# Value product placed ahead of the maxima's products, and self-attention's negated maxima subtracted as rows of 32-row tiles

### What is the reference?

```python
def attn(x, Wq, Wk, Wv):                      # x is layer-normed, (32, 112, 256); H = 16, hd = 16
    q = (x @ Wq.T).reshape(N, S, H, hd).transpose(0, 2, 1, 3)
    k = (x @ Wk.T).reshape(N, S, H, hd).transpose(0, 2, 1, 3)
    v = (x @ Wv.T).reshape(N, S, H, hd).transpose(0, 2, 1, 3)
    energy = jnp.einsum('nhqd,nhkd->nhqk', q, k)
    attn = jax.nn.softmax(energy / jnp.sqrt(jnp.float32(hd)), axis=3)
    out = jnp.einsum('nhql,nhld->nhqd', attn, v)
    return out.transpose(0, 2, 1, 3).reshape(N, S, D)
x = x + attn(layernorm(x)); x = x + xattn(layernorm(x), ctx, mask); x = x + moe(layernorm(x))
```

### What was edited?

The value product `v` moves from behind the third layer norm's turn to the front of `self_max`, and its copy on ScalarE moves with it; the second half of `self_max` moves in front of the turn of the second layer norm. VectorE writes the negated maxima into a 128-column tile `nm`, 4 columns of every 32 in use, the others zero. TensorE turns this tile (`n_turn`), so that row 32r+h holds the negated maxima of tile r's head h over the queries. ScalarE copies the turned tile four times (`neg_expand`), each time scaled by a mask that keeps one row of every 32, and gets `neg_rows` (128 x 4 x 112, bf16). `self_shift` becomes one product per 32-row tile, ones with that tile's rows of `neg_rows`, instead of two products per half. GpSimd's `diag` is gone, and both exponentials wait for one `self_shift`.

```diff
@@ -59,6 +59,7 @@
     f = lambda a: np.ascontiguousarray(a, dtype=np.float32)
     misc = np.zeros((P, 8 + 8 + 28 + 8 + 36 + 36 + T), np.float32)
     misc[:, 0:HT] = p[:, None] % RT // HD == np.arange(HT)[None]
+    misc[:, HQ:2 * HQ] = p[:, None] % RT == np.arange(HQ)[None]
     misc[:, 8:16] = np.arange(E)[None] - E
     misc[:, 16:44] = P * np.arange(28)[None]
     misc[:, 44:52] = REGION * np.arange(E)[None]
...
@@ -97,6 +98,7 @@
         ident = sb("ident", [P, P])
         misc = sb("misc", [P, 124 + T])
         head_of = misc[:, 0:HT]
+        row_of = misc[:, HQ:2 * HQ]
         token = sb("token", [P, B + 1], I32)
         b1 = sb("b1", [P, E, FC])
         small = sb("small", [P, 64])
...
@@ -160,7 +162,7 @@
         mask_rows = carve(P, [S], U8)
         mask_add = carve(P, [S + KT], BF16)
         first_row = carve(P, [2], BF16)
-        nm = carve(T, [H])
+        nm = carve(T, [P // RT, RT])
         nmx = carve(T, [G])
         ctxn = carve(KP, [KT, D])
         xn2 = carve(T, [D])
...
@@ -197,7 +199,7 @@
 
         qexp = [over(P, HT * T).rearrange("p (h t) -> p h t", h=HT) for _ in range(KC)]
         prob = over(T, H * T).rearrange("p (h t) -> p h t", h=H)
-        neg_diag = over(T, H * T // 2).bitcast(BF16).rearrange("p (h t) -> p h t", h=H)
+        neg_rows = over(P, HQ * T // 2).bitcast(BF16).rearrange("p (h t) -> p h t", h=HQ)
         wqk, wv = (over(P, KC * n).rearrange("p (c n) -> p c n", c=KC) for n in (2 * D, D))
 
         probx = sb("probx", [KP, KT, G * T])[:]
...
@@ -246,6 +248,7 @@
         pvx_ps = b5[0:T, 0:G * R].rearrange("p (g r) -> p g r", g=G)
         encT_ps = b5[:, 0:KC * T].rearrange("p (k t) -> p k t", k=KC)
         out_ps = b5[0:T, 0:D]
+        nT_ps = b6[:, 0:T]
         qk_ps = b6[:, 0:4 * T].rearrange("p (k t) -> p k t", k=4)
         v_ps = b6[0:T, 0:D]
         pvT_ps = b5[:, 0:VG * T].rearrange("p (g t) -> p g t", g=VG)
...
@@ -455,7 +458,7 @@
 
             def qk(b):
                 pe.wait_ge(Z["act_xT"], b + 1)
-                pe.wait_ge(Z["act_v"], b)
+                pe.wait_ge(Z["act_neg"], b)
                 for o in range(4):
                     for c in range(KC):
                         mm = pe.matmul(qk_ps[:, o, :], wqk[:, c, P * o:P * o + P], xnT[:, c, :],
...
@@ -523,12 +526,18 @@
                         pe.matmul(V[r // 2][0:T, r % 2, HT * T * o:HT * T * (o + 1)], kT[rows, o, :],
                                   qexp[o][rows, :, :], start=(o == 0), stop=False)
 
-            def self_shift(b, c):
-
-                pe.wait_ge(Z["pool_D"], KC * b + c + 1)
-                for n in range(2):
-                    mm = pe.matmul(V[c][0:T, n, 0:HQ * T], ones[0:T, 0:T],
-                                   neg_diag[:, HC * c + HQ * n:HC * c + HQ * n + HQ, :], start=False, stop=True)
+            def n_turn(b):
+                pe.wait_ge(Z["dve_smax"], KC * (b + 1))
+                pe.wait_ge(Z["act_v"], b + 1)
+                turn(nT_ps, nm.rearrange("p r h -> p (r h)"), T, P).then_inc(Z["pe_nT"], 1)
+
+            def self_shift(b):
+
+                pe.wait_ge(Z["act_neg"], b + 1)
+                for r in range(P // RT):
+                    rows = slice(RT * r, RT * r + RT)
+                    mm = pe.matmul(V[r // 2][0:T, r % 2, 0:HQ * T], ones[rows, 0:T], neg_rows[rows, :, :],
+                                   start=False, stop=True)
                 mm.then_inc(Z["pe_sexp"], 1)
 
             def xs_region(t, n):
...
@@ -658,33 +667,33 @@
                 if L_on:
                     cross_exp_last(L)
                 if S_on:
+                    v(S)
+                if S_on:
                     self_max(S, 0)
+                if S_on:
+                    self_max(S, 1)
                 if C_on:
                     x2_turn(C)
-                if S_on:
-                    self_max(S, 1)
                 if L_on:
                     cross_pv(L, C_on)
                 if S_on:
+                    n_turn(S)
+                if S_on:
                     self_scores(S)
                 if S_on:
-                    self_shift(S, 0)
+                    self_shift(S)
                 if C_on:
                     q_proj(C)
                 if L_on:
                     enc_turn(L)
                 if C_on:
                     k_turn(C)
-                if S_on:
-                    self_shift(S, 1)
                 if L_on:
                     out_proj(L)
                 if C_on:
                     q_turn(C)
                 if R_on:
                     x3_turn(R, C_on)
-                if S_on:
-                    v(S)
                 if R_on:
                     router_logits(R)
                 if N_on:
...
@@ -699,11 +708,11 @@
             spin(24)
             self_max(0, 0)
             self_max(0, 1)
-            spin(36)
+            v(0)
+            spin(20)
+            n_turn(0)
             self_scores(0)
-            self_shift(0, 0)
-            self_shift(0, 1)
-            v(0)
+            self_shift(0)
             x_turn(1)
             pe.wait_ge(Z["weights_ready"], 1)
             iteration(0, L_on=False, R_on=False, Q_on=False)
...
@@ -854,7 +863,7 @@
 
             def kT_copy(b):
                 act.wait_ge(Z["pe_qk"], b + 1)
-                act.wait_ge(Z["pe_sexp"], KC * b)
+                act.wait_ge(Z["pe_sexp"], b)
                 copy(kT[:], qk_ps[:, KC:2 * KC, :]).then_inc(Z["act_kT"], 1)
 
             def v_copy(b):
...
@@ -889,10 +898,17 @@
                 copy(qxT[:, :], qxT_ps).then_inc(Z["act_qT"], 1)
 
             def self_exp(b, c):
-                act.wait_ge(Z["pe_sexp"], KC * b + c + 1)
+                act.wait_ge(Z["pe_sexp"], b + 1)
                 act.wait_ge(Z["pe_pv"], b)
                 act.activation(prob[:, HC * c:HC * c + HC, :].rearrange("p (a h) t -> p a (h t)", a=2),
                                V[c][0:T, :, 0:4 * T], ACT.Exp, scale=HD ** -0.5).then_inc(Z["act_sexp"], 1)
+
+            def neg_expand(b):
+                act.wait_ge(Z["pe_nT"], b + 1)
+                act.wait_ge(Z["pe_sexp"], b)
+                for h in range(HQ):
+                    k = act.activation(neg_rows[:, h, :], nT_ps, ACT.Copy, scale=row_of[:, h:h + 1])
+                k.then_inc(Z["act_neg"], 1)
 
             def x3_copy(b):
                 act.wait_ge(Z["pe_x3T"], b + 1)
...
@@ -945,11 +961,15 @@
                 if L_on:
                     cross_exp(L, (2,))
                 if S_on:
+                    v_copy(S)
+                if S_on:
                     squares(S)
                 if C_on:
                     x2_copy(C)
                 if C_on:
                     ctx_k_copy(C)
+                if S_on:
+                    neg_expand(S)
                 if C_on:
                     ctx_v_copy(C)
                 if S_on:
...
@@ -964,8 +984,6 @@
                     x3_copy(R)
                 if C_on:
                     q_copy(C)
-                if S_on:
-                    v_copy(S)
                 if N_on:
                     x_copy(N)
 
...
@@ -1091,7 +1109,7 @@
             def q_expand(b, c):
 
                 dve.wait_ge(Z["act_kT"], b + 1)
-                dve.wait_ge(Z["pe_sexp"], KC * b)
+                dve.wait_ge(Z["pe_sexp"], b)
                 dve.tensor_tensor(qexp[c], qk_ps[:, c, :].unsqueeze(1).to_broadcast([P, HT, T]),
                                   head_of.unsqueeze(2).to_broadcast([P, HT, T]), ALU.mult)\
                    .then_inc(Z["dve_qexp"], 1)
...
@@ -1117,8 +1135,8 @@
 
             def self_max(b, c):
                 dve.wait_ge(Z["pe_smax"], KC * b + c + 1)
-                dve.wait_ge(Z["pool_D"], KC * b)
-                dve.tensor_reduce(nm[:, HC * c:HC * c + HC].rearrange("p (a h) -> p a h", a=2),
+                dve.wait_ge(Z["pe_nT"], b)
+                dve.tensor_reduce(nm[:, 2 * c:2 * c + 2, 0:HQ],
                                   V[c][0:T, :, 0:4 * T].rearrange("p a (h t) -> p a h t", t=T), AX.X, ALU.max,
                                   negate=True).then_inc(Z["dve_smax"], 1)
 
...
@@ -1266,6 +1284,7 @@
             dve.memset(neghalf[:], -0.5)
             dve.memset(ones_f[:], 1.0)
             dve.memset(mask_add[:, S:S + KT], 0.0)
+            dve.memset(nm, 0.0)
             link(dve.memset(first_row, 0.0))
             dve.memset(first_row[0:1, :], GD ** -0.5)
             dve.memset(mask_rows, 1).then_inc(Z["ones_ready"], 1)
...
@@ -1457,17 +1476,6 @@
                 pool.wait_ge(Z["pool_vc"], b + 1)
                 pool.tensor_tensor(rc[:], ssm[:], neghalf[0:KP, 0:KT], ALU.pow).then_inc(Z["pool_rc"], 1)
 
-            def diag(b):
-
-                pool.wait_ge(Z["pe_sexp"], KC * b)
-                for c in range(KC):
-                    pool.wait_ge(Z["dve_smax"], KC * b + c + 1)
-                    plain(pool)
-                    pool.affine_select(neg_diag[:, HC * c:HC * c + HC, :],
-                                       nm[:, HC * c:HC * c + HC].unsqueeze(2).to_broadcast([T, HC, T]),
```

(8 more changed lines are left out.)

### What did one profiled run look like?

The page is one execution under the profiler, slowest core; times in us unless marked ns, Lnnn a source line. Parts: engine busy times, 40 slices in busy tenths (PEclk is TensorE's granted clock), DMA queues, the critical chain, the costliest instruction groups (busy, mean ns, idle before and its releaser), DMA issues.

```text
span 884.8 us, 26402 instructions
## 1 busy us (share of the span) xinstructions
PE 849.6 (96%) x7885; PEld 728.5 (82%) x7886; DVE 518.1 (59%) x1596; ACT 457.4 (52%) x1318; POOL 348.5 (39%) x495
## 2 busy tenths in 40 slices
PE   7799999999999999999999999988999999999993
PEld 6588888888888888888888888777999999999992
DVE  4567777778777877788778777753222222222221
ACT  2356655665566565656555655532544445555550
POOL 2334434444454345334533443312343444344431
PEclk8899999999999999999999999999999999999997
DMA  6223433343334333322222225242112111111110
GB/s 176 68 76 95 112 94 76 91 112 91 80 88 114 88 90 83 114 61 68 61 62 61 68 66 140 94 153 79 43 51 54 53 54 49 54 51 53 49 49 9
DMA packets 37917, 69.16 MB, mean 78 GB/s; under 512 B 11442, under 2 KB 23201, under 8 KB 37506
## 3 DMA queue, kind: packets, MB, share of 16 engines
q1 hardware_dynamic: 31826, 55.93, 23.9%
q0 software_dynamic: 6064, 12.89, 4.9%
HBM read 57.25 MB, written 12.46 MB: 79 GB/s over the span
## 4 chain that ended last, share of the span: by engine, by line
PE 90%; DVE 2%; issue 2%; DMA 1%; ACT 1%; POOL 0%; ACTq 0%; DVEq 0%; POOLq 0%
PE pair L790 14%; PE bank L800 14%; PE bank L590 9%; PE bank L417 7%; PE bank L461 6%; PE pair L541 5%; PE bank L426 4%; PE pair L523 3%; PE pair L530 3%; PE bank L474 3%; PE bank L603 3%; PE bank L572 3%; PE bank L468 3%; PE pair L545 3%; PE pair L492 2%; PE pair L510 2%
## 5 line engine op out<-in xcount | busy, mean ns | idle before, releaser
L833 ACT ACTIVATE arena<-bank 128x224 f32<-128x224 f32 (+1 forms) x323 | 122.7, 390 | 146.9 <-PE bank L461 46.5
L790 PEld LDWEIGHTS pair<-arena 128*128 128x128 f32 x1120 | 130.4, 192 | 3.1 <-ACT arena L833 1.4
L790 PE MATMUL pair<-arena 128*128 128x128 f32 x1120 | 130.9, 275 | 0.9 <-ACT arena L833 0.9
L800 PE MATMUL bank<-mem,arena 128*128 x560 | 126.9, 380 | 1.6 <-ACT arena L1029 1.5
L800 PEld LDWEIGHTS bank<-mem,arena 128*128 128x128 f32 x560 | 103.7, 190 | 14.8 <-issue 2.2
L1029 ACT ACTIVATE arena<-pair,arena 128x128 f32<-128x128 f32 x280 | 76.0, 382 | 60.0 <-PE bank L800 58.3
L1437 POOL TENSOR_SCALAR arena<-arena 112x1 f32<-112x1 f32 x96 | 19.9, 207 | 191.6 <-DVE arena L1058 189.0
L907 ACT ACTIVATE probx<-pair,arena 125x448 f32<-125x448 f32 x96 | 57.4, 631 | 71.7 <-PE pair L545 71.7
L417 PE MATMUL bank<-ident,arena 112*128 112x112 f32 (+3 forms) x546 | 85.9, 271 | 5.0 <-issue 1.8
L1376 DVE COPY arena<-mem 128x1024 f32 x35 | 24.3, 694 | 112.6 <-PE pair L790 111.7
L590 PE MATMUL bank<-arena,probx 125*112 125x65 f32 x768 | 82.3, 264 | 0.2 <-ACT probx L907 0.2
(11 more groups left out here) (150 smaller groups left out, 1514.4 us busy)
## 6 DMA issues: line engine op xcount, KB each, us to landing
arena<-in_ctx SPq DMA_DIRECT2D x32, 375.0 KB
ctxT<-in_ctxT SPq DMA_DIRECT2D x32, 375.0 KB, 3.0
mem<-in_w SPq DMA_DIRECT2D x20, 512.0 KB, 7.9
mem<-in_w SPq DMA_DIRECT2D x2, 3072.0 KB, 13.5
mem<-in_x SPq DMA_DIRECT2D x32, 112.0 KB, 7.1
x_rows<-arena SPq DMA_DIRECT2D x32, 112.0 KB, 1.9
x_rows<-mem SPq DMA_DIRECT2D x32, 112.0 KB, 2.0
arena<-in_b SPq DMA_DIRECT2D x1, 1024.0 KB, 5.0
```

The lines of the kernel that those rows point to most:

```text
L790: mm = pe.matmul(hT_ps[odd][:, k, :], w1_now[:, c, P * k:P * k + P], xsT[:, c, :], start=(c == 0), stop=(c == KC - 1))
L800: mm = pe.matmul(y_ps, hidT[:, k, :], w2[:, e, FC + k, :], start=(k == 0), stop=(k == FC - 1))
L833: return act.activation(dst, src, ACT.Copy)
```

### What were the times without the change?

| | |
|---|---|
| time, median of 3 runs | 889.33 us (886.94 to 894.19) |
| the profiled execution's own time | 886.52 us |
| its span | 884.8 us |
| busy: PE, PEld, DVE, ACT, POOL | 849.6, 728.5, 518.1, 457.4, 348.5 us |
| PEclk | 0.8 to 0.9 of full speed or more in all but the last slice, mean 0.987 |
| one iteration of the loop (from one start of L474 at 299.94 us to the next at 317.51 us) | 17.57 us |

### What happened to the run time?

New time over old: 1.0168, so slower.

The changed kernel takes 905.33 us (median of 4 runs, 901.49 to 907.12) against 890.33 us for the kernel before (median of 4): ratio 1.0168, 95% interval 1.0132 to 1.0205. It is slower by about 15 us.

The account below looks back on a forecast made before the run. TensorE was taken to bound the loop. Per iteration -0.42 + 0.25 + 0.30 + 0.55 - 0.14 = +0.54 us, over 31 iterations +17 us, cut to +13 us: 902 us, range 882 to 912.

Parts of the forecast that it names:

- Less work on TensorE, and a wait at the output projection behind the lost second shift: Per iteration: shifts save 0.57 us, the turn adds 0.15, net -0.42; output projection waits about 0.30 us for ScalarE's encoding copy.
- Concurrent row tiles: In the new shift: four 32-row products in four row tiles overlap, estimated 0.27 us for the group.
- Wait of the shift for the copies: Between scores and shift: turn, four masked copies and latencies take 1.35 us, scores cover 1.1 us, so 0.25 us wait.
- Wait of the router's product: After the third norm's turn: with the value product moved away, the router's product waits about 0.55 us for ScalarE's copy.
- What the value product hides at the maxima: In front of the maxima, the moved value product hides only some 0.14 us of waiting for an exponential.
- Cutting the sum from 17 to 13 us: Over 31 iterations: the sum of +17 us was lowered to +13 us, as waits may overlap or shrink when ScalarE runs earlier.

### Why the forecast of a slower kernel was right, and where its terms were off

The change costs 0.51 us in each iteration of the loop (17.57 to 18.08 us); times 31 this is 16 us, of 15 us measured. It falls into three parts: +0.44 us for the masked copies, +0.22 us for the order, -0.14 us for the new shift.

- **Main cause: the four masked copies on ScalarE end after the scores, and the shift waits for them.** The turned maxima reach ScalarE as the scores begin; one copy takes 0.35 us, two 0.60 us, four 1.09 us. With nothing to wait for, the shift starts 0.85 us behind the scores; with four copies it starts 1.25 us behind. These copies cost some 13 us of the kernel's time. With fewer of them made, and so with the other heads' maxima left unsubtracted, the changed kernel with one copy took 891.33 us instead of 905.33 us (ratio to the kernel before 1.0019 instead of 1.0168), with two copies 890.88 us (ratio 0.9995). In the old order the same three copies cost as much (ratio 1.0086 against 0.9937). That is 0.43 to 0.44 us per iteration. Before, GpSimd built the diagonals mostly under the cross-attention's value product (314.37 to 316.34 us, the shift at 317.09), and in the steady loop no wait for it is in the list.
- **The second cause: the value product no longer covers ScalarE's copy of the third norm's turned tokens.** The router's product then waits: without the value product 1.34 us would pass between the output projection and the router's product (2.20 less its 0.86), and 1.95 pass. Idle products put into that gap changed no distance. Around the maxima the order saves 0.51 us. Only some 0.20 us of it is a wait for the second exponential, which the value product now covers. 0.31 us comes from the other half of the reordering: the maxima's two halves, in different row tiles, took 0.69 us with a turn between them and take 0.38 us next to each other. With 0.21 us more up to the next value product of the self-attention and 0.09 us less ahead of the scores this nets 0.22 us per iteration. Both moves were in every kernel with the new order, so this split rests on distances of starts and no run isolates it; where the 0.21 and the 0.09 us come from is not shown. With the order put back the changed kernel took 896.64 us (ratio 1.0086); the order alone, in the kernel before, 893.90 us (ratio 1.0041, 1.0007 to 1.0075), though its iteration was 0.26 us longer, which times 31 would be 8 us; that gap is not explained.
- **The saving: one product per tile.** With both costs taken away (old order, one masked copy) the kernel took 884.00 us, ratio 0.9937: 0.14 us per iteration gained. Four products in four row tiles take 0.30 us of TensorE's order, and two over 112 rows took 0.42 us, twice.

The forecast was 902 us, from a sum of +0.54 us per iteration cut down to +13 us. Step by step:

- *Less work on TensorE, and a wait at the output projection behind the lost second shift* (forecast -0.42 + 0.30 = -0.12 us): measured -0.14 us. The two old shifts took 0.84 us and the new one takes 0.30, so 0.54 us were saved (0.57 forecast); the turn adds 0.11 (0.15 forecast). The output projection starts 1.76 us behind the q projection; 1.87 us less the second shift's 0.42 would be 1.45, so 0.31 us of the saving turned into a wait for the copy of the encoding. Two terms that the forecast did not have nearly cancel: the shift starts 0.12 us sooner behind the scores, and the router's product 0.10 us later behind the output projection.
- *Concurrent row tiles*, on which the saving rested: shown by the new shift, four products of 0.39 us each in 0.40 us. "TensorE: Matmul & The Clock Gate" of the Trainium skill, in "Part 3: Packing small matmuls", says that products in distinct 32-row groups run concurrently; the trace agrees with it.
- *Wait of the shift for the copies* (forecast 0.25 us): the right mechanism with the wrong size, and so ranked last of the three waits. It measured 0.40 us, and 0.44 with what hangs on it. The copies' own length was forecast well (1.05 us against 1.09). The step that failed is the cover: the scores were given 1.1 us, near their recorded length of 1.03 us, while the next group can start 0.85 us behind their start, or 1.04 us behind the start of the turn ahead of them. The chain of turn, copies and latencies, forecast at 1.35 us, took 1.25 us from the scores' start and 1.44 us from the turn's. A run's length includes the tail that the next group overlaps.
- *Wait of the router's product* (forecast 0.55 us): 0.61 us, plus 0.21 us behind it that was not forecast.
- *What the value product hides at the maxima* (forecast 0.14 us of waiting for an exponential): some 0.20 us, near the forecast. What the forecast put at nothing is that the same change sets the maxima's two halves side by side, 0.31 us more. Together the other work in this stretch fell from 1.48 to 0.97 us.
- *Cutting the sum from 17 to 13 us* because waits may overlap was not borne out. The waits sit at different places of the iteration and add: 0.0149 for the copies in either order, 0.0082 for the order with one copy or four.

So the total came out near because errors cancelled: the copies cost 0.19 us more than forecast, the order 0.19 us less (0.22 against 0.55 - 0.14 = 0.41). In the order's part the unforeseen gain of the joined maxima (0.31 us) outweighed the unforeseen loss behind the router's product (0.21 us). The closeness of 902 and 905.33 us is luck to that extent; the direction rested on waits that are there.

By the list of waits of the changed kernel the order would be the main cause: it puts 12.1 us to the router's product and 6.0 us to the shift. The runs turned that round: such a list shows neither what a reordering saves elsewhere nor the part of a wait that lies under the modelled end of the group before.

### What carries over to other kernels?

When a helper step moves from an engine that nothing waits for to one in the chain, compare its whole chain (turn, copies, latency) with the distance of starts of the work that covers it, not with that work's length; here two copies were free and four cost 13 us. The chain begins with the turn: in the changed kernel's timeline VectorE has the last maxima at 323.80 us (321.71 + 2.09), but the turn starts at 324.20 us, behind the cross-attention's value product in TensorE's order. An earlier turn might win back part of the wait; no run tried it. A group that is moved to fill one gap uncovers what it filled before: measure both stretches from start to start. Look in each stretch at what else has moved, too: here setting two groups in different row tiles next to each other seems to have saved more than the wait that the moved product covers. Only a kernel with each part of the change alone shows which part pays.

### What did the runs show of the hardware?

- Copies on ScalarE of 128x112 from PSUM: 0.35 us for one, 0.60 for two, 1.09 for four, so 0.25 us for each one more. Back to back they overlap about 0.1 us.
- The step from products over 32 rows to a product over 112 rows took longer than the step to further 32-row products: 0.96 us between the starts of scores and shift in the kernel before, 0.84 to 0.85 us in the kernels that waited for nothing. "TensorEngine Tiling (Array Packing)" of the Trainium skill, in "Tiling Modes", says that changing the tiling mode drains the engine. The 0.11 us agree with it, but no run here isolated the drain.
- Maxima's products of 32 rows in two row tiles each, 8 and 8: 0.34 and 0.35 us from start to start with a turn between them, 0.38 us for all 16 next to each other.
- A list of waits can show half of a wait: 0.22 us for the shift, where taking the cause away moved its start by 0.40 us.
- Runs of one kernel differ with the granted clock: the kernel before took 885.19 us at a mean of 0.993 and 896.89 us at 0.978. Differences of under 1% between single profiled executions therefore say little, while the distances of starts inside an iteration, at full clock, mostly repeat to 0.01 us within one execution; the distance up to the self-attention's value product varied by up to 0.17 us.
